# Expert stage: which engine rounds h and the weights, and which takes the remainders

### What is the reference?

```python
E, K = (8, 2); EH, SH = (512, 1024)
cap = ...                      # 1280 kept pairs for each expert
kept_w, kept_pair = jax.lax.top_k(wmat, cap)
xe = xf[kept_tok]              # (8, 1280, 256)
h = gelu(einsum('ecd,ehd->ech', xe, fc1_w) + fc1_b, approximate=False)
oe = einsum('ech,edh->ecd', h, fc2_w) + fc2_b
y = zeros((N, C)).at[kept_tok].add(oe * kept_w[..., None])
```

### Which lines change?

Four things are changed in the expert stage. ScalarE rounds h by a second Gelu from the same bank into the fp32r tile, ahead of the fp32 one. ScalarE rounds the weights in four quarters of 512 columns. VectorE takes the remainders of the quarters, three in the second chunk (j = 1, 2, 3) and the last in the third (j = 0). GpSimd is left with the scatters.

```diff
@@ gpsimd
-            def low_weights(e, n):
-                pool.wait_ge(w_high, e + 1)
-                pool.tensor_tensor(w_lo[n][:, :, :], w_raw[:, :, :], w_hi[n][:, :, :].bitcast(F32), ALU.subtract).then_inc(w_ready, 1)
...
-                    if m % CH == 1 and follows(k, m, CH):
-                        low_weights(2 * k + m // CH + 1, (m // CH + 1) % 2)
                     pool.wait_ge(y_ready, n + 1)
@@ scalar
+            def high_weights(e, n, q):
+                act.wait_ge(w_in, 16 * (e + 1))
+                act.activation(quarter(w_hi[n], q), quarter(w_raw, q), ACT.Identity).then_inc(w_high, 1)
+
+            for q in range(PIECES):
+                high_weights(0, 0, q)
+                if q == 1:
+                    high(0, 0)
...
                         act.wait_ge(h_filled, JC * n + j + 1)
+                        if j == 3 or precedes(k, m):
+                            act.wait_ge(y_done, JC * n + j - 2)
+                        act.activation(h_hi[b][:, 0:cols], bank_h[j % 2][:, 0:cols], ACT.Gelu, bias=b1[m // CH][:, j:j + 1])
                         if j >= 2 or precedes(k, m):
                             act.wait_ge(h_ready, JC * n + j - 1)
                         act.activation(h_f[j % 2][:, 0:cols], bank_h[j % 2][:, 0:cols], ACT.Gelu,
                                        bias=b1[m // CH][:, j:j + 1]).then_inc(h_act, 1)
+                        if m % CH == 1 and follows(k, m, CH):
+                            high_weights(2 * k + m // CH + 1, (m // CH + 1) % 2, j)
@@ vector
-            def high_weights(e, n):
-                dve.wait_ge(w_in, 16 * (e + 1))
-                dve.tensor_copy(w_hi[n][:, :, :], w_raw[:, :, :]).then_inc(w_high, 1)
+            def low_weights(e, n, q):
+                dve.wait_ge(w_high, PIECES * e + q + 1)
+                dve.tensor_tensor(quarter(w_lo[n], q), quarter(w_raw, q), quarter(w_hi[n], q).bitcast(F32), ALU.subtract).then_inc(w_ready, 1)
...
                         dve.wait_ge(h_act, JC * n + j + 1)
-                        if j == 3 or precedes(k, m):
-                            dve.wait_ge(y_done, JC * n + j - 2)
-                        dve.tensor_copy(h_hi[b][:, 0:cols], h_f[j % 2][:, 0:cols]).then_inc(h_high, 1)
-                        dve.wait_ge(h_high, JC * n + j + 1)
                         dve.tensor_tensor(h_lo[b][:, 0:cols], h_f[j % 2][:, 0:cols], h_hi[b][:, 0:cols].bitcast(F32), ALU.subtract).then_inc(h_ready, 1)
...
-                        if j == 2 and m % CH == 1 and follows(k, m, CH):
-
-                            high_weights(2 * k + m // CH + 1, (m // CH + 1) % 2)
+                        if m % CH == 1 and j and follows(k, m, CH):
+                            low_weights(2 * k + m // CH + 1, (m // CH + 1) % 2, j - 1)
+                        if m % CH == 2 and j == 0 and follows(k, m, CH):
+                            low_weights(2 * k + m // CH + 1, (m // CH + 1) % 2, 3)
```

More of the change, by code:

```diff
@@ L1361, in run_experts @@
         sp_past = sem("e_sp_past"); pool_past = sem("e_pool_past")
-        w_high = sem("e_w_high"); w_ready = sem("e_w_ready"); w1_first = sem("e_w1_first")
+        w_high = sem("e_w_high"); w_ready = sem("e_w_ready")
         xe_in = [common["xe0_in"], sem("e_xe1")]
@@ L1365, in run_experts, with quarter @@
         picked = sem("e_picked"); slot_info = sem("e_slot_info")
-        h_filled = sem("e_h_filled"); h_act = sem("e_h_act"); h_high = sem("e_h_high"); h_ready = sem("e_h_ready")
+        h_filled = sem("e_h_filled"); h_act = sem("e_h_act"); h_ready = sem("e_h_ready")
         y_done = sem("e_y_done"); y_sum = sem("e_y_sum"); y_ready = sem("e_y_ready")
         added = [sem("e_added0"), sem("e_added1")]
+        PIECES = 4
+        def quarter(t, q):
+            return t[:, q // 2, q % 2 * EH:(q % 2 + 1) * EH]
         def chunks_before(k, m, p):
@@ L1433, in body @@
                             if isinstance(n, int) and n == 0:
-                                sp.wait_ge(w_ready, 1)
-                                sp.wait_ge(w1_first, 2)
+                                sp.wait_ge(w_ready, PIECES)
                             else:
@@ L1450, in _ @@
         def _(pool):
-            def low_weights(e, n):
-                pool.wait_ge(w_high, e + 1)
-                pool.tensor_tensor(w_lo[n][:, :, :], w_raw[:, :, :], w_hi[n][:, :, :].bitcast(F32), ALU.subtract).then_inc(w_ready, 1)
-            pool.wait_ge(w_high, 1)
-            pool.tensor_tensor(w_lo[0][:, 1], w_raw[:, 1], w_hi[0][:, 1].bitcast(F32), ALU.subtract).then_inc(w_ready, 1)
             pool.wait_ge(common["x_out"], 16 * NS)
@@ L1489, in high @@
                 ins.then_inc(t_high, 1)
-            high(0, 0)
+            def high_weights(e, n, q):
[5 more added lines that the diff above has]
+                    high(0, 0)
             def body(k):
@@ L1498, in body @@
                     for j in range(JC):
+                        b = ring(m, j)
                         act.wait_ge(h_filled, JC * n + j + 1)
+                        if j == 3 or precedes(k, m):
+                            act.wait_ge(y_done, JC * n + j - 2)
+                        act.activation(h_hi[b][:, 0:cols], bank_h[j % 2][:, 0:cols], ACT.Gelu, bias=b1[m // CH][:, j:j + 1])
                         if j >= 2 or precedes(k, m):
@@ L1544, in slot_values @@
                 dve.tensor_tensor(weight[m % 3][:, 0:t], part0[:, 0:t], part1[:, 0:t], ALU.add).then_inc(slot_info, 1)
[L1546 to L1550, removed]
+            low_weights(0, 0, 0)
+            low_weights(0, 0, 1)
             low(0, 0)
+            low_weights(0, 0, 2)
+            low_weights(0, 0, 3)
             slot_values(0, 0)
@@ L1624, in up @@
                     if isinstance(n, int) and n == 0:
-                        pe.wait_ge(w1_first, 2)
+                        pe.wait_ge(w_ready, PIECES // 2)
                     else:
-                        pe.wait_ge(w_ready, 2 * k + f + 1)
+                        pe.wait_ge(w_ready, PIECES * (2 * k + f + 1))
                 if j >= 2 or precedes(k, m):
@@ L1639, in down @@
                 if j == 0 and isinstance(n, int) and n == 0:
-                    pe.wait_ge(w_ready, 1)
+                    pe.wait_ge(w_ready, PIECES)
                 if j == 0 and not (isinstance(n, int) and n < 2):
```

### Where does the old version spend its time?

The page is one execution under the profiler, slowest core; times in us unless marked ns, Lnnn a source line. Parts: engine busy times, 40 slices in busy tenths (PEclk is TensorE's granted clock), DMA queues, the critical chain, the costliest instruction groups (busy, mean ns, idle before and its releaser), DMA issues. The chain is left out here.

```text
span 933.5 us, 17102 instructions
## 1 busy us (share of the span) xinstructions
PE 797.9 (85%) x6122; PEld 661.3 (71%) x6122; DVE 634.2 (68%) x1321; ACT 417.9 (45%) x644; POOL 438.3 (47%) x358
## 2 busy tenths in 40 slices
PE   2789999999999874686999999929898898898893
PEld 2666777777777543565788899928797797797783
DVE  4657888888878824868888523226776877877772
ACT  3247777777776652462343444402232232222230
POOL 5543333334323003752444577750755647557555
PEclk9569999999999996787999999968898899998997
DMA  6988789879866102990000132233452363351202
GB/s 153 138 110 133 105 124 121 128 108 120 123 86 97 12 2 57 242 252 9 24 23 23 34 124 82 77 94 102 68 132 86 55 142 80 66 125 49 61 15 22
DMA packets 84183, 84.05 MB, mean 90 GB/s; under 512 B 14909, under 2 KB 80982, under 8 KB 83088
## 3 DMA queue, kind: packets, MB, share of 16 engines
q1 hardware_dynamic: 69520, 73.22, 41.2%
q0 software_dynamic: 14592, 9.88, 6.4%
HBM read 32.63 MB, written 33.88 MB: 71 GB/s over the span
## 5 line engine op out<-in xcount | busy, mean ns | idle before, releaser
L498 DVE TENSOR_REDUCE row_max<-bankM 128x4 f32<-128x1024 f32 x128 | 157.0, 1227 | 58.8 <-PE bankM L616 56.0
L1469 POOL DMA_INDIRECT out_dram<-y_w,tok x80 | 134.0, 1675 | 130.3 <-DVE y_w L1568 82.8
L401 ACT ACTIVATE probs<-bankS 128x1024 f32<-128x1024 f32 x128 | 131.5, 1027 | 76.4 <-PE bankS L629 76.1
L1502 ACT ACTIVATE e_h_f<-e_bank_h,fc_b 128x512 f32<-128x512 f32 (+1 forms) x96 | 59.4, 618 | 199.6 <-PE e_bank_h L1603 169.8
L1290 PE MATMUL acc<-sh_hi,h_parts 128*128 128x256 f32 x512 | 102.9, 285 | 0.0
L1648 PE MATMUL e_acc<-fc_hi,e_h_hi 128*128 128x256 f32 x320 | 93.7, 293 | 4.0 <-DVE e_h_lo L1582 3.9
L1032 ACT ACTIVATE h_parts<-bank_t,sh_b 128x512 fp32r<-128x512 f32 x64 | 44.1, 689 | 112.9 <-PE bank_t L1236 111.2
L1603 PE MATMUL e_bank_h<-xeT_hi,fc_hi 128*128 128x512 f32 (+1 forms) x192 | 73.5, 383 | 23.6 <-POOL fc_lo L1453 12.1
L1648 PE MATMUL e_acc<-fc_lo,e_h_hi 128*128 128x256 f32 x320 | 90.6, 283 | 0.0
L1648 PE MATMUL e_acc<-fc_hi,e_h_lo 128*128 128x256 f32 x320 | 90.5, 283 | 0.0
L1290 PEld LDWEIGHTS acc<-sh_hi,h_parts 128*128 128x128 f32 x512 | 83.8, 190 | 2.3
(11 more groups left out here) (231 smaller groups left out, 2049.0 us busy)
## 6 DMA issues: line engine op xcount, KB each, us to landing
slots_dram<-zero_row SPq DMA_DIRECT2D x1, 10400.0 KB, 45.9
k_st<-k_hi SPq DMA_DIRECT2D x64, 128.0 KB
q_st<-q_hi SPq DMA_DIRECT2D x64, 128.0 KB, 4.2
scratch<-in_fcT_dram SPq DMA_DIRECT2D x8, 1024.0 KB, 4.9
scratch<-slots_dram SPq DMA_DIRECT2D x8, 520.0 KB, 4.4
xe<-slots_dram SPq DMA_DIRECT2D x8, 520.0 KB, 4.4
x_res<-in_x_dram SPq DMA_DIRECT2D x16, 256.0 KB, 6.5
ctx_raw<-in_ctxT_dram SPq DMA_DIRECT2D x16, 256.0 KB, 6.5
```

What stands on the lines that cost most here:

```text
L401: act.activation(probs[:, at:at + 2], bankS[:, :, :, :], ACT.Exp, scale=float(DK) ** -0.5).then_inc(exp_done, 1)
L498: dve.tensor_reduce(row_max[:, :, :, pair].rearrange("r c p -> r p c"), bankM[:, :, :, :], AX_X, ALU.max).then_inc(m_free, 1)
L1469: pool.indirect_dma_start(out=dram["out"].rearrange("b s d -> (b s) d"), out_offset=bass.IndirectOffsetOnAxis(ap=tok[m % 3][:, j:j + 1], a ...
L1502: act.activation(h_f[j % 2][:, 0:cols], bank_h[j % 2][:, 0:cols], ACT.Gelu, bias=b1[m // CH][:, j:j + 1]).then_inc(h_act, 1)
```

### How long did it take before?

| what | before |
|---|---|
| time of the profiled execution | 935.43 us (its span 933.5 us) |
| busy over the span: TensorE, VectorE, ScalarE, GpSimd | 85%, 68%, 45%, 47% |
| experts' Gelu on ScalarE (L1502), x96 | 59.4 us, mean 618 ns |
| rounding of h on VectorE (L1580), x96 | 38.7 us, mean 403 ns |
| remainder of h on VectorE (L1582), x96 | 58.1 us, mean 606 ns |
| rounding of the weights on VectorE (L1513), x7 | 8.7 us, mean 1246 ns |
| remainder of the weights on GpSimd (L1453), x7 | 35.9 us, mean 5126 ns |
| weighting of the rows on VectorE (L1568), x80 | 45.9 us, mean 632 ns |
| granted TensorE clock from 876 to 884 us, 884 to 888, 888 to 892 | 1.00, 0.60, 0.97 |

### What happened to the run time?

Faster: a run takes 3.0% less time than it did.

The kernel after takes 904.37 us (median; 901.7 to 906.7), the kernel before 931.86 us beside it. The ratio is 0.9702, with a 95% interval of 0.9659 to 0.9745. The profiled execution of after has a span of 901.7 us, against 933.5 us. That is more than the medians differ by. The profiled execution of before was 3.6 us slower than its median, and in it the first `up` of the experts starts at 631.1 us, in that of after at 628.8 us. This difference of 2.3 us stands already at the first turning of tokens (626.67 against 624.38 us), so it is not put down to the change. From that first `up` to the start of the last `down` product with fc_lo it is 918.0 - 631.1 = 286.9 us before and 885.9 - 628.8 = 257.1 us after. So 29.8 us came out of the expert stage.

The account below looks back on a forecast made before the run. TensorE was taken to bound the expert stage, losing time at seven expert changes. The sum was 7 x (5.3 - 1.2) = 29 us, with 5.3 the middle of 4.5 and 6, giving 903 us, range 893 to 917.

Parts of the forecast that it names:

- The low clock behind each wait: First `up` after each expert change: 2.90 us in place of 1.39, so a change costs 4.5 us at least, up to 6.
- VectorE held up by GpSimd: VectorE's weighting of four tiles: 4.55 us beside GpSimd's remainder, 1.14 alone, so 3.4 us leave the block ending at the change.
- What remains: Third chunk: VectorE's 7.4 us of work against TensorE's 6.3 leaves a wait of about 1.2 us for the remainder of h.
- The second Gelu: ScalarE, path from `up` to the remainder: longer by about 0.2 us, within some 4 us of slack; VectorE loses the rounding.
- The way to no gain: VectorE's block stays as long because scatters slow it; the next `down` waits 3 us, low clock follows, time about 929 us.

### Why was the prediction right?

**The cause.** The main cause of the gain is that the remainder of the next expert's weights left GpSimd, and so is ready before TensorE needs it. Before, GpSimd took it in one operation of 5.12 us behind its scatters, and TensorE waited for it at each of seven expert changes, 21.1 us in all. After, at the last change the last quarter is ready 5 us early, and no such wait is left. With the weights moved alone the kernel took 903.23 us, a ratio of 0.9665 to the kernel before; with the rounding of h moved alone it took 930.9 us. With the whole change and only the last quarter of the weights made late it took 920.31 us, so lateness alone brings back 14 to 16 us, about half of the gain. GpSimd's operation cost time in a second way too, by holding VectorE up.

**The low clock behind each wait.** The forecast was 3.0 us of waiting at each change and at least 1.5 us of slow matmuls behind it, and its sum took 2.3 us of them, 16 us in seven. The expert stage got shorter by 29.8 us. Waits make 16.4 us of that, and 13.4 us, or 1.9 us for each change, are left for the clock, whose granted mean in that stretch rose from 0.93 to 0.99. So the step held on the average, and its term was 2.6 us too large. It did not hold at each change: in the kernel before, at the fourth of the seven, TensorE stood for 2.50 us and soon after for 1.33 us, and the granted clock stayed at 1.00.

**VectorE held up by GpSimd.** The forecast read from one overlap that GpSimd's operation held the weighting up by 3.4 us, and that this would go. It did: the 80 weightings fell from 45.9 to 23.2 us. The sum gave this hold no price of its own, but in the kernel before it had one. Behind the wait for the weights TensorE stood once more at four of the seven changes, for 0.5 to 1.3 us and 3.4 us in all, until the remainder of h came from VectorE, behind the block of other work with the held-up weighting in it. The chain of the kernel before goes through that block at the first five changes, and through the wait of `up` for the weights only at the last two. This is the first of them; start us, us, what:

```profile
660.53 1.21 DVE y L1561 x2
661.76 4.53 DVE y_w L1568 x4
...
668.06 1.65 PE e_acc L1648 x6
669.71 2.56 PE e_bank_h L1603 x6
```

Without the wait for the weights the hold costs far more. With an idle operation of 4.2 us on GpSimd, for which nobody waits, the kernel after goes back to 926.41 us, and TensorE waits 19.6 us for the remainder of h. That is 0.8% less than the kernel before, so taking GpSimd's operation off TensorE's path alone would have given little. It had to leave GpSimd at that time.

**What remains.** The forecast put a wait of about 1.2 us for the remainder of h at each change, 8.4 us in seven. Measured were 4.8 us, or 0.7 us each. The way to this number was wrong: it set all of VectorE's work in the third chunk, 7.4 us, against 6.3 us of TensorE's. The timeline of VectorE in the kernel after shows that it is not full there; in brackets, idle us before it and what ended them:

```profile
849.97 0.43 DVE L1586 TENSOR_TENSOR e_h_lo<-e_h_f,e_h_hi 128x256 fp32r<-128x256 f32 x1 [1.04 <-ACT e_h_f L1509]
851.09 1.29 DVE L1530 TENSOR_TENSOR xeT_lo<-e_bank_t,xeT_hi 128x512 fp32r<-128x512 f32 x2 [0.70 <-ACT xeT_hi L1484]
```

VectorE's block of other work begins only when TensorE has turned the next tokens and ScalarE has rounded them. From the end of the turning to the remainder of h that `down` needs it is 6.2 us (849.94 to 856.15 us), and TensorE has 5.6 us of matmuls for that time. The difference is the wait of 0.63 us. With the rounding of h back on VectorE, about 1.4 us more work in the third chunk, the wait grew to 1.1 us only, as one rounding alone lies between the block and that remainder.

The sum also lacked a term. TensorE now waits 4.3 us for the token loads, which before had cost 0.5 us. The chain of the kernel after at the longest of these waits; start us, us, what:

```profile
824.37 0.68 ACT e_h_f L1509
825.42 0.62 ACT xeT_hi L1484
...
827.35 0.61 DVE y L1569
829.47 7.50 DMA scratch<-slots_dram
837.01 0.66 PE e_bank_t L1618 x4
837.67 2.56 PE e_acc L1653 x12
840.24 1.78 PE e_bank_h L1608 x6
```

The load of the third chunk stands on its queue behind the next expert's weights, and these wait for the sum of the chunk before. That sum comes behind ScalarE's second Gelu. TensorE stood 1.91 us for this load, and the matmuls behind it ran at the low clock, 2.56 us in place of 1.41 for twelve `down`.

All waits other than the one for the weights so grew from 3.9 + 0.5 = 4.4 us to 4.8 + 4.3 = 9.1 us, by 4.7 us, where the sum took off 8.4 us. That is 3.7 us less, and the gain from the clock was 2.6 us smaller than in the sum. The two errors cancel, so it is partly luck that the 29 us lie so near to the measured gain of 27.5 us (29.8 us in the expert stage of the profiled executions).

**The second Gelu.** The forecast was a path longer by 0.2 us within some 4 us of slack, and VectorE relieved of its rounding. ScalarE's busy time rose from 417.9 to 482.7 us, VectorE's fell from 634.2 to 583.2 us, and with the rounding back on VectorE the time was the same within the intervals. The slack was there for the remainder of h but not for the token loads. From the end of an expert's second `up` to the sum that releases the loads it is 4.2 us in the kernel after (at its sixth change), and 3.9 us in the kernel before. With the second Gelu alone added to the kernel before, TensorE waited 4.3 us for token loads, in place of 0.5 us; with the weights moved alone it waited 1.6 us. What this half of the change saves in waits for h it loses at the loads. The 0.3 us are only a part of that loss: the load at the longest wait itself took 7.5 us against 6.2 us in the kernel before, and why stays open.

**The way to no gain** was said to be a block on VectorE that stays as long, because the scatters slow it. With only scatters on GpSimd the block ran at its usual times, and its weighting of four tiles took 1.14 us. At the seven changes of the kernel after no scatter stands beside the weighting, as the scatters of the chunk before are done by then (852.2 us against 853.6 us at the last change). So the block was not held up; what a scatter beside the weighting would do is not shown.

### What carries over to other kernels?

Find the engine that works last before the bounding engine's wait, and move that piece to an engine with time at that moment; among the three engines that serve TensorE, busy shares would have pointed at VectorE (68%) here and not at GpSimd (47%). When an elementwise operation on GpSimd overlaps VectorE, look for a VectorE operation on SBUF that takes many times its usual time: it is the next cause in line once the first is mended. Count a wait of TensorE for more than its length. When an engine off the critical path gets more work, look for the loads that are released behind it. To forecast a wait, follow the one path that ends in it, as an engine's whole work in the stretch can be longer or shorter than that path.

### What did the runs show of the hardware?

- GpSimd's `tensor_tensor` on 128 x 2048 takes 5.12 us beside VectorE with an fp32r output and two different inputs, and 4.19 us with an fp32 output and one tile for all three operands. Which of the differences counts was not tested.
- Once the weighting read PSUM, the hold went to the next VectorE operation on SBUF, however small: a `tensor_scalar` of four columns took 2.58 us in place of 0.22 us. In the kernel before, the first of the weightings took up to 3.83 us in place of 0.35 us.
- TensorE's clock fell behind most of the long waits, but not behind all, and not always at once. These are its matmuls at the last change with the last quarter of the weights made late:

```profile
868.64 0.47 PE L1608 MATMUL e_bank_h<-xeT_hi,fc_hi 128*128 128x512 f32 x1 [2.33 <-issue]
868.95 0.40 PE L1608 MATMUL e_bank_h<-xeT_lo,fc_hi 128*128 128x512 f32 x1
869.18 0.40 PE L1608 MATMUL e_bank_h<-xeT_hi,fc_lo 128*128 128x512 f32 x1
...
869.88 0.62 PE L1608 MATMUL e_bank_h<-xeT_hi,fc_lo 128*128 128x512 f32 x1
...
871.58 0.63 PE L1608 MATMUL e_bank_h<-xeT_hi,fc_hi 128*128 128x512 f32 x1
```

  The first matmuls after 2.33 us of idling keep the full level (0.23 us from start to start, 2.4 GHz), and those from 869.88 us on have the lower one (1.2 GHz). In the kernel before, behind 3.14 us of idling, the starts were 0.43 us apart at once, and the granted clock was 0.50 from 886 to 888 us. In the run with the late quarter, behind 2.49 us at the third change they were 0.43 us apart at once, and behind 2.56 and 2.48 us at the fourth and fifth the granted clock stayed at 1.00. Behind the 0.63 us of idling in the kernel after it stayed at 1.00 too; behind the 1.91 us for a token load it was 0.50 from 838 to 840 us. The Trainium skill, page "TensorE: Matmul & The Clock Gate", section "Wait — 56ns, not 53.3ns?", gives 426.7 ns for 512 columns at the lower level and 215.7 ns at the upper. The traces agree at the lower (0.43 us) and are a little longer at the upper (0.23 us).
